# Edge filters in groups of eight tiles, used one group later, with SyncE's stores moved behind the next load

## The chip, the cores and the metric

The kernel runs on one core of one Trainium2 chip. The metric is the device time of one execution in microseconds. The kernel before has a median of 5247.58 us over 3 runs (5245.71 to 5248.98). In the text TensorE is PE in the profile, VectorE is DVE, ScalarE is ACT, GpSimd is POOL and SyncE is SP; PEld is TensorE's loading of weights.

## The reference

A graph network of four layers over 3125 nodes with 128 features and 103125 edges; each layer is preceded by a layer norm and a relu and adds to the node features. Cut to what matters here:

```python
h = jnp.maximum(_layernorm(x, axis=-1), 0.0)
x = x + _L0_gnn_ref(h, ...)        # attention over edges, softmax per source
h = jnp.maximum(_layernorm(x, axis=-1), 0.0)
x = x + _L1_gnn_ref(h, src, dst)   # mean over incoming edges
h = jnp.maximum(_layernorm(x, axis=-1), 0.0)
x = x + _L2_gnn_ref(h, edge_attr_32, edge_weight, edge_index, ...)
h = jnp.maximum(_layernorm(x, axis=-1), 0.0)
x = x + _L3_gnn_ref(h, edge_index, ...)   # attention in 8 heads, two norms

# inside _L2_gnn_ref: the filter of an edge, from its 32 attributes alone
h = x @ w_in + b_in
Wij = ssp(f_ij @ w_f1 + b_f1) @ w_f2 + b_f2        # ssp(v) = softplus(v) - log 2
Wij = Wij * rcut_ij[:, None]                       # edge_weight
agg = jax.ops.segment_sum(h[idx_j] * Wij, idx_i, num_segments=n_atoms)
```

The change concerns `Wij` only. It depends on no node, so the kernel computes it at the very start.

## The kernel before

**Tiles.** The edges lie in 806 tiles of 128, in 31 superblocks of 26 tiles. A superblock has two halves of 14 and 12 tiles (`GK`); each half has a buffer of attributes and one of filter rows.

**The filter loop.** For each superblock every engine runs through a list of groups, `BODY_SUBS`: 4, 4, 4, 2 and 4, 4, 2, 2 tiles, eight groups. A group takes these steps. TensorE transposes the attributes of up to four tiles at once (`attr_T`, L2134); ScalarE copies the result out of PSUM (`attr_copy`, L1005); TensorE multiplies by the first weights, two tiles to a product, since 2 x 64 hidden features fill 128 rows (`attr_hidden`, L2144); ScalarE forms |v|, relu(v), exp(-|v|) and the logarithm (L1025 to L1030); GpSimd adds relu and logarithm (`hidden`, L889), which is the softplus; TensorE puts the bias of the second layer into PSUM (L2153) and adds the products with the second weights (`attr_filter`, L2156); ScalarE copies that out (`filter_copy`, L1014); GpSimd multiplies it by the edge weights into the half's rows (`weighted`, L899); SyncE stores the rows of a whole half (`filter_rows`, L650) to a table in memory and loads the attributes of the half after next (`attributes`, L636 to L643).

**Order of the loop.** Each engine's order is written out by hand. In step n TensorE does the hidden products of group n+1, the transpose of group n+2 and the filter products of group n. ScalarE does the four functions of n, the attribute copy of n+2 and the filter copy of n-1; GpSimd the sum of n and the multiply of n-1. Buffers and PSUM banks alternate by n % 2. SyncE's queue holds, for each half in turn, the load for the next superblock (after `attr_used`, which TensorE raises when it starts the hidden products of the half's last group) and the store of the same half of the superblock before (after `flt_m`, the count of multiplies).

**What runs beside it.** VectorE ranks the edges within 49 classes meanwhile (L1352 to L1357), then needs the offsets of the classes: TensorE forms them (`offsets`, L2115, L2116) after `FLT_RANK` = 12 superblocks of the filter loop. VectorE then works out the places (L1370 to L1400). From superblock `FLT_PLACE` = 23 on TensorE also sorts keys, four times per superblock (`sort_keys`, L2125, 26 products each, 31 sorts in all), with one-hot tables that VectorE builds (`sort_tables`, L1410, L1415, L1420) and a result that it fetches (`sorted_keys`, L1426). After the last sort come the keys, the tables of the layers and the passes over the edges, in which GpSimd also scatters the stored filter rows.

## Time and profile before

| | before |
|---|---|
| median of 3 runs | 5247.58 us |
| profiled execution | 5246.27 us |
| span of its core | 5244.6 us |
| mean granted clock of TensorE | 0.714 |
| busy: PE, PEld, DVE, ACT, POOL | 75%, 57%, 57%, 19%, 27% |

Reading it: the span is what the profiled execution took between its first and last instruction. The busy time is per engine and overlaps; it is an average over stages of different nature. The granted clock is a share of 2.4 GHz, so 0.5 is 1.2 GHz. The lines of the profile that matter most here are those of the first 800 us, which is 6 of the page's 40 slices; there TensorE's row reads 488888 in tenths and its clock 655555.

### The profile page before, as it was taken

The page shows a single profiled execution, that of the slowest core. Times are in us where ns is not written, and L with a number is a line of the kernel's source. Part 1 is how long each engine was busy: PE and PEld are TensorE (multiplying, and loading weights), DVE is VectorE, ACT ScalarE, POOL GpSimd, SP SyncE. Part 2 cuts the span into 40 slices and gives each one's busy share as a digit, 9 for nine tenths or more (in the row PEclk, how much of TensorE's full clock was granted, in tenths as well). Part 3 has the DMA queues.
Part 4 walks back from the last instruction along what each step waited for, and adds up shares of the span by engine and source line. Part 5 has one row for each costly group of instructions (what it writes and reads, how often), then busy time and mean ns, then how long its engine had stood idle before and what let it go on. Part 6 is the DMA issues. An engine that isn't in the chain of part 4 may idle for free.

```text
span 5244.6 us, 105841 instructions
## 1 busy us (share of the span) xinstructions
PE 3956.3 (75%) x34430; PEld 3000.6 (57%) x34464; DVE 2999.5 (57%) x4591; ACT 1002.2 (19%) x2359; POOL 1409.9 (27%) x1443
## 2 busy tenths in 40 slices
PE   4888883577477599996799993666665888888884
PEld 3556662455244477774566762555642577777762
DVE  6859373233333266666533332555534788888885
ACT  3667651000000011112111111000012211111111
POOL 3657565666677666600000000000000000000000
PEclk6555555555555588887677775677675899999996
DMA  2222212455111322210100001222210111111110
GB/s 52 54 56 61 54 47 50 143 182 182 53 34 37 72 80 81 76 42 13 50 0 0 0 0 27 94 89 91 91 40 31 56 60 58 58 58 59 62 40 13
DMA packets 287112, 307.45 MB, mean 59 GB/s; under 512 B 173154, under 2 KB 206692, under 8 KB 287044
## 3 DMA queue, kind: packets, MB, share of 16 engines
q1 hardware_dynamic: 256292, 253.67, 16.3%
q0 software_dynamic: 30752, 52.88, 3.3%
q8 instruction: 43, 0.70, 0.1%
q14 instruction: 25, 0.20, 0.0%
HBM read 239.97 MB, written 66.47 MB: 58 GB/s over the span
## 4 chain that ended last, share of the span: by engine, by line
PE 33%; issue 23%; DVE 8%; DMA 6%; ACT 2%; SPq 2%; DVEq 0%; POOL 0%; POOLq 0%; PEldq 0%; PEld 0%
PE acc L2336 7%; PE small L2303 5%; PE acc L2255 5%; DMA big<-krow_d 5%; PE acc L2289 4%; PE small L2346 3%; DVE big L1211 2%; DVE big L1259 2%; DVE big L1736 1%; PE small L2302 1%; PE acc L2426 1%; PE small L2367 1%; PE acc L2015 1%; PE acc L1984 1%; PE acc L1991 1%
## 5 line engine op out<-in xcount | busy, mean ns | idle before, releaser
L936 POOL DMA_INDIRECT tab_m<-big,idx_a x806 | 894.1, 1109 | 295.6 <-issue 237.9
L971 POOL PARTITION_ALL_REDUCE zall<-zsum x1 | 0.4, 424 | 2898.9 <-DVE zsum L1952 2898.9
L2458 PE MATMUL acc<-big 128*128 x4836 | 621.9, 276 | 0.0
L2458 PEld LDWEIGHTS acc<-big 128*128 128x128 bf16 x4836 | 457.4, 97 | 129.7 <-issue 0.4
L1205 DVE TENSOR_SCALAR big<-big,iota_p 128x1792 bf16<-128x1792 f16 (+1 forms) x403 | 261.0, 674 | 263.1 <-DMA big<-krow_d 253.0
L2336 PE MATMUL acc<-big 128*128 128x128 bf16 x2418 | 357.0, 256 | 32.2 <-issue 30.5
L2303 PE MATMUL small<-big 128*128 128x128 f32 x1612 | 354.2, 355 | 0.0
L2218 PE MATMUL acc<-big 128*128 x1612 | 260.2, 190 | 101.1 <-DVE ed L1513 41.8
L1211 DVE TENSOR_TENSOR big<-iota,s_al 128x5376 bf16<-128x5376 f16 (+1 forms) x62 | 171.0, 2759 | 278.1 <-PE acc L2336 191.3
L2255 PE MATMUL acc<-big 128*128 128x12 bf16 x1612 | 253.7, 190 | 98.0 <-issue 77.7
L2336 PEld LDWEIGHTS acc<-big 128*128 128x128 bf16 x2418 | 238.2, 101 | 156.1 <-issue 42.9
L2303 PEld LDWEIGHTS small<-big 128*128 128x128 f32 x1612 | 307.9, 238 | 22.1
L2289 PE MATMUL acc<-big 128*128 x1612 | 244.3, 221 | 54.2 <-DVE big L1205 49.4
L2367 PE MATMUL small<-big 128*128 (+1 forms) x2418 | 134.5, 217 | 198.3 <-DVE big L1736 138.6
L899 POOL TENSOR_TENSOR big<-hT,big 128x256 f32<-128x256 f32 x248 | 230.3, 929 | 171.5 <-ACT hT L1014 167.5
L2255 PEld LDWEIGHTS acc<-big 128*128 128x128 bf16 x1612 | 169.0, 105 | 183.4 <-issue 91.6
L2218 PEld LDWEIGHTS acc<-big 128*128 128x128 bf16 x1612 | 168.0, 104 | 185.1 <-issue 97.7
L2387 PE MATMUL acc<-big 128*128 128x64 bf16 x4836 | 272.0, 224 | 1.6 <-DVE big L1188 1.6
L2387 PEld LDWEIGHTS acc<-big 128*128 128x128 bf16 x4836 | 244.2, 118 | 16.4 <-issue 1.8
L2475 PE MATMUL small<-big,tabs 128*128 128x128 bf16 x2418 | 180.2, 219 | 92.8 <-DVE tabs L1919 91.7
L1125 ACT ACTIVATE tabs<-acc 128x512 f32<-128x512 f32 x248 | 128.3, 517 | 629.8 <-PE acc L2449 629.8
L2367 PEld LDWEIGHTS small<-big 128*128 128x128 bf16 x2418 | 113.5, 113 | 220.4 <-DVE big L1736 146.1
(314 smaller groups left out, 7490.2 us busy)
## 6 DMA issues: line engine op xcount, KB each, us to landing
big<-krow_d SPq DMA_DIRECT2D x93, 448.0 KB, 4.5
big<-krow_s SPq DMA_DIRECT2D x62, 448.0 KB
big<-krow_s SPq DMA_DIRECT2D x62, 384.0 KB
big<-krow_d SPq DMA_DIRECT2D x62, 384.0 KB, 3.8
tab_lin<-big SPq DMA_DIRECT2D x31, 448.0 KB, 2.5
big<-tab_lin POOLq DMA_DIRECT2D x31, 448.0 KB
big<-tab_m SPq DMA_DIRECT2D x31, 448.0 KB, 3.3
ed<-krow_s SPq DMA_DIRECT2D x31, 448.0 KB, 3.6
```

What stands on the lines that cost most here:

```text
L899: nc.gpsimd.tensor_tensor(mrows[:, b, k0:k0 + k, :], wrows[n % 2][:, 0:k, :], ew[:, bass.ds(i * BODY + (GO[b] + k0), k)].unsqueeze(2).broa ...
L936: nc.gpsimd.indirect_dma_start(tab_m[:, :], bass.IndirectOffsetOnAxis(ap=idx_a[:, b, k:k + 1].bitcast(U32), axis=0), back[b][:, k, :], Non ...
L1205: return nc.vector.tensor_scalar(out, row, iota_p[:, half:half + 1], None, ALU.is_equal)
L1211: return nc.vector.tensor_tensor(hot, split2(iota_2[:, 0:2 * n], 2).unsqueeze(1).broadcast_to(list(hot.shape)), split2(key[:, bass.ds(i * ...
L2218: mm(o, hotT_a[b][w][:, tile], parts_of(slots_a[:, 2 * w * W3:][:, bass.ds(slots[k] * W3, W3)], 0), start=w == 0, stop=False)
L2255: ins = mm(acc_row[:, 2 * w * DEN_W:][:, bass.ds(slots[k] * DEN_W, 3 * H0)], hot[:, k // 2, w * P:(w + 1) * P, k % 2], exp_st[b][:, k, :], ...
L2289: ins = mm(o, hotT_c[b][w][:, k * P:(k + 1) * P], slots_w[:, 2 * w * 3 * WC:][:, bass.ds(slots[k] * (3 * WC), 3 * WC)], start=w == 0, stop ...
L2303: ins = mm(small[:, 0:P], wide_of(b)[0][:, k, :], hotw_c[b][:, k * P:(k + 1) * P], start=False, stop=False)
L2336: ins = mm(acc_row[:, w * P:][:, bass.ds(blocks[k] * P, P)], hots[:, k // 2, w * P:(w + 1) * P, k % 2], hotd[:, k // 2, :, k % 2], start=F ...
L2367: ins = mm(small[:, (k - k0) * F2:(k - k0 + 1) * F2], hotT_e[b][:, k * P:(k + 1) * P], wins[:, bass.ds(i * (3 * F2) + s * F2, F2)], start= ...
L2387: ins = mm(to, hot[:, k // 2, w * P:(w + 1) * P, k % 2], x[:, k, :], start=False, stop=False)
L2458: ins = mm(o, hotT_f[b][w][:, tile], slots_kv[:, 2 * w * 6 * D + part * 2 * D:][:, bass.ds(slots[k] * (6 * D), 2 * D)], start=w == 0 and p ...
```

## The change

Groups have up to eight tiles instead of four: 8, 6 and 8, 4, so four groups per superblock. A group of more than four tiles takes two transposes, side by side in one PSUM bank, and up to four hidden and four filter products; ScalarE's and GpSimd's operations on it are up to 512 elements wide. TensorE does the filter products of group n-1 instead of n in step n, ScalarE the filter copy of n-2, GpSimd the multiply of n-2: two parts stand between the two layers of a group where there was one. Two waits are added for it: GpSimd's sum waits for the filter products of two groups before (`flt_W`), ScalarE's first function for the sum of two groups before (`flt_hid`). The row of second biases is repeated eight instead of four times, so four more small loads and wider row operations (3 x 992 instead of 3 x 736) at the start. `FLT_RANK` is 13 instead of 12. A key sort stands behind each group instead of behind every second. In SyncE's queue the store beside a load is that of the other half, one group later.

The diff, cut to its core:

```diff
-SUBS = [[(0, 4), (4, 4), (8, 4), (12, 2)], [(0, 4), (4, 4), (8, 2), (10, 2)]]
+TSUB = 8
+SUBS = [[(0, 8), (8, 6)], [(0, 8), (8, 4)]]
...
-FLT_RANK, FLT_PLACE, SORTS = 12, 23, 4
+FLT_RANK, FLT_PLACE, SORTS = 13, 23, 4
...
-        ROWS += [("L2_gnn_b_f2", F2)] * SUB
+        ROWS += [("L2_gnn_b_f2", F2)] * TSUB
...
-            with sp.Fori(1, ITERS - 1) as i:
-                for b in range(2):
-
-                    sp.wait_ge(attr_used, i * 2 + (b - 1))
-                    sp.nop(nofuse=True)
-                    attributes(b, i * SE + GO[b] * P, P)
-                    filter_rows(i - 1, b)
...
+            def attributes_of(i, b, edges):
+
+                sp.wait_ge(attr_used, i * 2 + (b - 1))
+                sp.nop(nofuse=True)
+                attributes(b, i * SE + GO[b] * P, edges)
...
+            with sp.Fori(2, ITERS - 1) as i:
+                attributes_of(i, 0, P)
+                filter_rows(i - 2, 1)
+                attributes_of(i, 1, P)
+                filter_rows(i - 1, 0)
...
             def hidden(i, n):
                 k = BODY_SUBS[n][3]
+                pool.wait_ge(flt_W, i * len(BODY_SUBS) + (n + 1))
                 pool.wait_ge(flt_ln, i * len(BODY_SUBS) + (n + 1))
...
                     hidden(i, n)
-                    if n:
-                        weighted(i, n - 1)
+                    if n > 1:
+                        weighted(i, n - 2)
...
+                    act.wait_ge(flt_hid, n1)
                     act.wait_ge(flt_h, n1)
...
-                    if n:
-                        filter_copy(i, n - 1)
+                    if n > 1:
+                        filter_copy(i, n - 2)
...
-                nc.tensor.transpose(acc[0:kn * R, n % 2, 0:P], attrs[:, b, k0 * R:(k0 + kn) * R], ident[:, :])\
-                    .then_inc(flt_T, 1)
+                for j, c in quads(kn):
+                    ins = nc.tensor.transpose(acc[0:c * R, n % 2, j // SUB * P:(j // SUB + 1) * P],
+                                              attrs[:, b, (k0 + j) * R:(k0 + j + c) * R], ident[:, :])
+                ins.then_inc(flt_T, 1)
...
-                    attr_filter(i, n)
-                    if n % 2 and n // 2 < sorts:
-                        sort_keys(i * SORTS + (n // 2 - FLT_PLACE * SORTS), n // 2 % 2)
+                    if n:
+                        attr_filter(i, n - 1)
+                    elif not first:
+                        attr_filter(i - 1, len(BODY_SUBS) - 1)
+                    if n < sorts:
+                        sort_keys(i * SORTS + (n - FLT_PLACE * SORTS), n % 2)
```

TensorE in the loop before, two steps: hidden products of one group, transpose of the next, bias (L2153) and filter products of the group before. L2144 is `attr_hidden`, L2134 `attr_T`, L2156 `attr_filter`.

```order
L2144 MATMUL acc<-va,hT 128x128 x2
L2134 MATMUL acc<-ident,big 64x128
L2153 MATMUL acc<-rows,ones_bf 128x256
L2156 MATMUL acc<-hT,big 128x128 x2
L2140 REGISTER_ALU
L2144 MATMUL acc<-big,hT 128x128
L2133 ISA
L2134 MATMUL acc<-ident,big 128x128
L2153 MATMUL acc<-rows,ones_bf 128x256
L2156 MATMUL acc<-hT,va 128x128 x2
```

And now, two steps again, with L2172 for `attr_hidden`, L2159 for `attr_T`, L2181 and L2184 for `attr_filter`:

```order
L2172 MATMUL acc<-va,hT 128x128 x4
L2159 MATMUL acc<-ident,big 128x128
L2180 REGISTER_ALU
L2181 MATMUL acc<-rows,ones_bf 128x512
L2184 MATMUL acc<-hT,va 128x128 x4
L2166 REGISTER_ALU
L2172 MATMUL acc<-big,hT 128x128 x2
L2157 ISA
L2159 MATMUL acc<-ident,big 128x128 x2
L2181 MATMUL acc<-rows,ones_bf 128x384
L2184 MATMUL acc<-hT,big 128x128 x3
```

The filter products of a step now belong to the group in the same buffer as the step's hidden products (both `va`, then both `big`), that is two groups before, where they were those of the group just before; and four products stand in a row.

SyncE's queue in the loop before: L636 to L643 are loads of attributes, L650 stores of filter rows (896 columns for the first half, 768 for the second).

```order
L636 ISA [waits attr_used]
L636 DMA big<-in_edge_attr_dram 128x14x32
L648 ISA
L650 ISA [waits flt_m]
L650 DMA tab_lin<-big 128x896
L639 ISA [waits attr_used]
L639 DMA big<-in_edge_attr_dram 128x11x32
L643 ISA
L643 DMA big<-in_edge_attr_dram 128x32
L648 REGISTER_ALU
L650 ISA [waits flt_m]
L650 DMA tab_lin<-big 128x768
```

And now, with L643 to L650 for the loads and L657 for the stores:

```order
L643 ISA [waits attr_used]
L643 DMA big<-in_edge_attr_dram 128x14x32
L655 ISA
L657 ISA [waits flt_m]
L657 DMA tab_lin<-big 128x768
L646 ISA [waits attr_used]
L646 DMA big<-in_edge_attr_dram 128x11x32
L650 ISA
L650 DMA big<-in_edge_attr_dram 128x32
L655 ISA
L657 ISA [waits flt_m]
L657 DMA tab_lin<-big 128x896
```

The stores have changed places: behind the load of the first half stands the store of the second half, two superblocks back, and behind the load of the second half that of the first half, one superblock back.

## Rows read from the trace of the kernel before

**Rows 1.** Windows: length, busy PE PEld DVE ACT POOL, clock, DMA, GB/s.
```profile
71.00:343.00 272.00, 227.38 (x821) 162.31 (x822) 193.47 (x243) 182.03 (x578) 169.39 (x191) 0.53 0.21 55
...
525.00:591.00 66.00, 60.61 (x224) 43.32 (x224) 0.22 (x1) 48.59 (x155) 29.91 (x52) 0.53 0.23 64
591.00:799.00 208.00, 173.22 (x1328) 134.29 (x1327) 151.95 (x153) 116.58 (x371) 137.73 (x126) 0.57 0.17 45
```

**Rows 2.** Waits of VectorE, 70 to 800: total, times, longest.
```profile
DVE big L1426 <- PE acc L2125: 96.4, 16, 67.5
...
DVE big L1370 <- PE small L2116: 49.2, 4, 44.5
```

**Rows 3.** Single lines: ns min/median/max, first and last start.
```profile
L1357 DVE TENSOR_TENSOR big<-big x49: 579/870/1042, 71.8 to 301.4; 128x806 f16<-128x806 f16 x49
...
L2115 PE MATMUL acc<-big,before x8: 275/631/1034, 343.2 to 354.6; 128*128 128x496 f32 x6, 128*128 128x31 f32 x2
...
L1410 DVE TENSOR_TENSOR big<-iota,hT x31: 849/862/1153, 514.3 to 782.5; 128x676 f16<-128x676 f16 x31
...
L2125 PEld LDWEIGHTS acc<-big x416: 97/121/153, 591.3 to 794.6; 128*128 128x128 f16 x139
```

**Rows 4.** Timeline of weight loads, one quiet stretch: start, us.
```profile
562.00 0.10 PEld L2153 LDWEIGHTS acc<-rows,ones_bf 3*128 3x128 bf16 x1 [0.22 <-issue]
562.22 0.50 PEld L2156 LDWEIGHTS acc<-hT,va 128*128 128x128 f32 x2
...
568.02 0.97 PEld L2144 LDWEIGHTS acc<-va,hT 128*128 128x128 f32 x4
568.87 0.18 PEld L2134 LDWEIGHTS acc<-ident,big 128*64 128x64 f32 x1
569.43 0.10 PEld L2153 LDWEIGHTS acc<-rows,ones_bf 3*128 3x128 bf16 x1 [0.38 <-issue]
569.76 0.93 PEld L2156 LDWEIGHTS acc<-hT,big 128*128 128x128 f32 x4 [0.22 <-issue]
570.91 0.50 PEld L2144 LDWEIGHTS acc<-big,hT 64*128 64x128 f32 x2 [0.22 <-issue]
```

**Rows 5.** Timeline: seven transposes in a row.
```profile
55.65 1.76 PE L2101 MATMUL acc<-ident,big 128*128 128x128 f32 x7 [6.59 <-DVE exv L1305]
```

**Rows 6.** Groups of GpSimd by form, 530 to 588: busy us, mean ns.
```profile
L889 POOL TENSOR_TENSOR va<-va 128x256 f32<-128x256 f32 x9 | 6.5, 723 | 8.9 <-ACT va L1030 8.9
...
L889 POOL TENSOR_TENSOR big<-big 128x128 f32<-128x128 f32 x6 | 2.7, 452 | 2.7 <-ACT big L1030 2.7
```

**Rows 7.** Waits of TensorE for GpSimd, 70 to 800: total, times, longest.
```profile
PE acc L2156 <- POOL big L889: 67.7, 79, 2.6
...
PE acc L2156 <- POOL va L889: 38.1, 48, 3.0
```

**Rows 8.** Timeline of the start.
```profile
15.97 1.22 SPq L608 DMA_DIRECT2D hT<-in_L_gnn_b_f_dram  x4
...
32.93 0.52 DVE L1291 CAST hT<-hT 3x736 bf16<-3x736 f32 x1
...
40.09 0.53 DVE L1299 CAST rows<-hT 3x736 bf16<-3x736 f32 x1
```

**Rows 9.** Waits of VectorE, 600 to 790: total, times, longest.
```profile
DVE big L1426 <- PE acc L2125: 23.0, 14, 1.9
DVE big L1426 <- PE small L2125: 19.7, 14, 1.4
```

**Rows 10.** Timeline of weight loads around one key sort.
```profile
664.98 1.41 PEld L2125 LDWEIGHTS small<-big 128*128 128x128 f16 x26
666.30 0.95 PEld L2144 LDWEIGHTS acc<-big,hT 128*128 128x128 f32 x4
```

**Rows 11.** One more window, columns as in rows 1.
```profile
681.00:684.40 3.40, 1.39 (x9) 0.83 (x8) 3.40 (x3) 3.13 (x11) 3.11 (x3) 0.94 0.11 44
```

**Rows 12.** Landing of the load of line 636.
```profile
DMA to landing us min/median/max: 3.1/3.1/3.5
```

More of the change, by code:

```diff
@@ L94 @@
 assert TILES == ITERS * BODY and NCLS * CLS == NP and CPC * CLS == CH and BLKS * P == NPX
-assert FLT_PLACE + -(-ITERS // SORTS) == ITERS
+assert FLT_PLACE + -(-ITERS // SORTS) == ITERS and SORTS == len(BODY_SUBS)
 def sub_at(i, n):
@@ L268, in build @@
         mrows = cnt[:, 0:2 * G * F2].rearrange("p (a k f) -> p a k f", a=2, f=F2)
-        attrT, hid, hid_r, hid_e = ([v[:, n * SUB * P:(n + 1) * SUB * P] for v in (va[:, :], vb)] for n in range(4))
+        halves = [Room(v, NP) for v in (va[:, :], vb)]
+        attrT = [h.take(TSUB // SUB * P) for h in halves]
+        hid, hid_r, hid_e = ([h.take(TSUB // 2 * P) for h in halves] for _ in range(3))
         w_f1_pairs, w_f2_pair = (hT[0:rows_, at_:at_ + w_] for rows_, at_, w_ in
@@ L273, in build @@
         r.at = (SUB + 2) * F2
-        wrows = [split2(r.take(SUB * F2), F2) for _ in range(2)]
+        wrows = [split2(r.take(TSUB * F2), F2) for _ in range(2)]
         place_p, place_t, src_c, dst_c = (r.take(TILES, F16) for _ in range(4))
@@ L429, in build @@
             at += width
-        b_f2_sub = rows[:, ROW_N - SUB * F2:]
+        b_f2_sub = rows[:, ROW_N - TSUB * F2:]
         ROW["kv"] = rows[:, O0 + F2 + D:O0 + F2 + 3 * D]
@@ L571, in pairs, with quads @@
             return [(j, min(2, kn - j)) for j in range(0, kn, 2)]
+        def quads(kn):
+            return [(j, min(SUB, kn - j)) for j in range(0, kn, SUB)]
         def hidden_of(v, kn):
@@ L654, in _ @@
                 attributes(b, GO[b] * P, P)
-            with sp.Fori(1, ITERS - 1) as i:
-                for b in range(2):
-                    sp.wait_ge(attr_used, i * 2 + (b - 1))
-                    sp.nop(nofuse=True)
-                    attributes(b, i * SE + GO[b] * P, P)
-                    filter_rows(i - 1, b)
-            for b in range(2):
-                sp.wait_ge(attr_used, (ITERS - 1) * 2 + b - 1)
-                attributes(b, (ITERS - 1) * SE + GO[b] * P, LASTE)
-                filter_rows(ITERS - 2, b)
+            def attributes_of(i, b, edges):
+                sp.wait_ge(attr_used, i * 2 + (b - 1))
+                sp.nop(nofuse=True)
+                attributes(b, i * SE + GO[b] * P, edges)
+            attributes_of(1, 0, P)
+            attributes_of(1, 1, P)
+            filter_rows(0, 0)
+            with sp.Fori(2, ITERS - 1) as i:
[3 more added lines that the diff above has]
+                filter_rows(i - 1, 0)
+            attributes_of(ITERS - 1, 0, LASTE)
+            filter_rows(ITERS - 3, 1)
+            attributes_of(ITERS - 1, 1, LASTE)
+            filter_rows(ITERS - 2, 0)
+            filter_rows(ITERS - 2, 1)
             for b in range(2):
@@ L917, in _ @@
                 filters(i, False)
-            weighted(ITERS - 1, len(BODY_SUBS) - 1)
+            for n in (2, 1):
+                weighted(ITERS - 1, len(BODY_SUBS) - n)
             def fetch(i, b):
@@ L1010, in filter_copy @@
                 n1 = i * len(BODY_SUBS) + (n + 1)
-                act.wait_ge(flt_W, n1)
+                act.wait_ge(flt_W, n1 + 2)
                 act.wait_ge(flt_m, n1)
@@ L1045, in _ @@
             filters(ITERS - 1, False, True)
-            filter_copy(ITERS - 1, len(BODY_SUBS) - 1)
+            for n in (2, 1):
+                filter_copy(ITERS - 1, len(BODY_SUBS) - n)
             stage("krow_cp", krow_sb.rearrange("p b w e -> p b (w e)"), acc[:, 0:IB, 0:2 * P], ACT.Copy)
@@ L2158, in attr_filter, with filters @@
                 ins.then_inc(flt_W, 1)
-            def filters(i, last, sorts=0):
+            def filters(i, first=False, last=False, sorts=0):
                 for n in range(len(BODY_SUBS)):
@@ L2175, in _ @@
             attr_T(0, 1)
-            with pe.Fori(0, FLT_RANK) as i:
-                filters(i, False)
+            pe.sem_inc(flt_W, 2)
+            filters(0, True)
+            with pe.Fori(1, FLT_RANK) as i:
+                filters(i)
             offsets()
             with pe.Fori(FLT_RANK, FLT_PLACE) as i:
-                filters(i, False)
+                filters(i)
             with pe.Fori(FLT_PLACE, ITERS - 1) as i:
-                filters(i, False, SORTS)
-            filters(ITERS - 1, True, ITERS - (ITERS - 1 - FLT_PLACE) * SORTS)
+                filters(i, sorts=SORTS)
+            filters(ITERS - 1, last=True, sorts=ITERS - (ITERS - 1 - FLT_PLACE) * SORTS)
+            attr_filter(ITERS - 1, len(BODY_SUBS) - 1)
             begin(pe, "keys_mm")
```

22 lines of the change are left out of this document (14 added, 8 removed).

## Prediction

> **What bounds the kernel now.** The cores' view gives one core, a span of 5244.6 us and a time of 5246.3 us for the profiled execution, 1.3 us under the median of 5247.6 us. The sum below is a saving; it is taken from 5246.3 us and moved to the median by adding 1.3 us.
>
> Next I read the windows by stage. Everything the change touches lies in the first 800 us, where TensorE runs the loop of edge filters while VectorE ranks, places and sorts the keys. What follows hangs on the last key sort, so a saving there shortens the run one for one. TensorE is busy for 227.38 of the first 272 us, at a granted clock of 0.53, which is nearly all at 1.2 GHz; GpSimd is busy for 169.39 us of them [rows 1].
>
> Then the waits of VectorE. It waits 44.5 us for the class offsets, which TensorE forms only after 12 iterations of the loop, and 67.5 us for the first key sort, which comes in iteration 23 [rows 2]. The single lines place these: the offsets start at 343.2 us, while VectorE's last rank operation starts at 301.4 and ends near 302; the first table operation of the sorts is at 514.3; the sorts run from 591.3 to 794.6 [rows 3]. So TensorE's loop bounds all stages, with VectorE 40 to 65 us ahead of it at two places. One iteration takes (343.2 - 71)/12 = 22.7 us in the first stage. Of it (67.7 + 38.1)/31 = 3.4 us is waiting for GpSimd's hidden sums [rows 7].
>
> **TensorE's own work per iteration.** The quiet timeline gives the prices [rows 4]. Two f32 products of 128 columns take 568.87 - 568.02 = 0.85 us, 0.427 each. A transpose with the gap behind it takes 0.56. A bias product takes 0.33 at 256 columns and 562.22 - 562.00 = 0.22 at 128, so 0.11 per 128 columns, and I take 0.55 for 512 and 0.44 for 384. Before a product over 64 rows 1.15 - 0.85 = 0.30 is lost, and I put as much behind it. A transpose right behind another costs (1.76 - 0.42)/6 = 0.22, with 0.42 for the last one's own length [rows 5].
>
> Before: 13 hidden and 13 filter products 11.1; 8 transposes 4.5; 5 x 0.33 + 3 x 0.22 = 2.3; two such losses at each of the three 64-row groups 1.8; sum 19.7. With 3.4 of waits that is 23.1, against 22.7 measured, so the prices are a little high.
>
> After: the same 26 products 11.1. The groups are 8, 6, 8 and 4 tiles, so four transposes at 0.56 and three at 0.22, 2.9. Bias 0.55 + 0.44 + 0.55 + 0.33 = 1.9. Two losses, 0.6. Sum 16.5; I take 16.6 in the first stage and 16.9 from the offsets to the first sort, where the loop refills once. The removed part is thus 3.1 us of starts and gaps plus 3.4 us of waits.
>
> **Do the waits go?** The hidden sum of a group is now used one group later. Between the two, TensorE has besides what it had before a full product group, and the shortest, of four tiles, is 0.85 + 0.56 + 0.33 + 0.85 = 2.6 us; the longest wait so far was 3.0 and the mean 105.8/127 = 0.8 [rows 7]. Against it stand wider operations: GpSimd's sum takes 452 ns at 128 and 723 ns at 256 columns, so 0.27 per 128, and about 1.26 at 512 [rows 6], 0.54 more. 2.6 covers 0.8 + 0.54 and about as much again on ScalarE; I cost the remaining wait at nothing. Were the cover gone it would be 3.4 again, the upper end. GpSimd has the same columns in 8 instead of 16 instructions; its 169.39/12 = 14.1 us per iteration [rows 1] is still under 16.6, so it does not take over, but it has only 2.5 us in hand.
>
> Two waits are new. GpSimd's sum of group n also waits for the filter products of group n-2, which free its buffer; behind it in the queue stands a multiply, and TensorE's products of group n wait for it. Those products of n-2 follow TensorE's hidden products of n by one or two transposes and take at most 0.55 + 1.71 = 2.3 us, so they end about 3 us behind these, while ScalarE, between its copies, has four dependent functions to run on the same hidden products; ScalarE was busy 182.03/12 = 15.2 us per iteration with 48 instructions [rows 1], of which 25 are left. ScalarE's own new wait is for the sum two groups back, a whole group earlier. I cost both at nothing, at most a few tenths per group; that upper end is in the rival that keeps waits.
>
> **Start.** Four more loads of 3 x 64 cost 1.22 us on SyncE's queue. The chain of ten row operations runs from 32.93 to 40.62, 7.7 us at 736 elements [rows 8]; at 992 it is between nothing and 256/736 = 35% longer; nearly all of it is elements, so +2.5. Together +3.7.
>
> **Rank and offsets.** VectorE ends the ranks at 302.1 + 3.7 = 305.8. Its L1357 takes a median of 870 ns where 579 is the least [rows 3], about 0.3 x 49 = 14 us of delay that I lay to GpSimd's operations. These are half as many, twice as long: between -14 and +14; I take +3, since TensorE ends its 13 iterations early and GpSimd then rests. So 309.
> The Trainium skill (SBUF — State Buffer, Who interferes with whom) says that the pair of ports shared by VectorE and GpSimd goes to whoever starts first for a whole instruction, and the other fully blocks; by it alone, with GpSimd's instruction doubled, the term would be the +14. The row's 870 against 579 agrees with blocking.
> TensorE ends 13 iterations at 71 + 3.7 + 13 x 16.6 = 290.5 and waits here for VectorE: the offsets come at 309 instead of 343.2. That the count went from 12 to 13 costs nothing as long as an iteration is under 18 us.
>
> **To the first sort.** The offsets take TensorE 354.6 + 0.3 - 343.2 = 11.7 us [rows 3]. Then 10 iterations and the first group of iteration 23: 309 + 11.7 + 169 + 3.6 = 493. VectorE has its first table 514.3 - 343.2 = 171.1 us after the offsets and one table (5.4) later, 485.5: no longer 67 us ahead but 8. First sort 493 instead of 591.3: -98.
>
> **Sorts.** 31 sorts, 30 intervals: (793.2 - 591.3)/30 = 6.73 us now. VectorE waits 42.7/28 = 1.5 us in each [rows 9], so its own work is 5.2. After: TensorE 16.6 + 4 x 1.32 [rows 10] = 21.9 per iteration, 5.5 per sort, with steps between 4.8 and 6.2. Two engines within 0.3 us of each other hold each other up in the uneven steps; I take 5.7. 30 x 5.7 = 171, instead of 201.9: -31.
>
> **SyncE.** A store now waits for a multiply that comes two groups behind its sum; the load is freed at the last hidden group of its half, and its next transpose comes two groups later, at least 7 us. Of that, 0.4 of issue and 3.1 of landing [rows 12] are used, and the store ahead holds it by up to 1. No wait.
>
> **Sum.** Last sort at 493 + 171 = 664 instead of 793: -129 us. 5246.3 - 129 = 5117, at the median 5118.
>
> **Rivals.**
> *The waits stay.* The wider ScalarE and GpSimd operations eat the added group, and 2 us per iteration remain: 18.6. Then 13 iterations end at 316, the first sort is at 518, the sorts take 6.1: 701, so -92, 5155. For it: GpSimd's 14.1 busy of 16.6. Against: 2.6 of cover on a mean wait of 0.8.
>
> *VectorE becomes the bound.* At 485.5 its first table is there; 30 x 5.2 puts the last sort at 642: -151, 5096. It needs TensorE faster than by my prices. For it: in one window the clock was granted at 0.94 and the loop's engine was idle for more than half of the 3.4 us [rows 11], that is, its work was done sooner. Against: over the loop the clock stays at 0.53 to 0.57 though TensorE is busy for 84 to 92% [rows 1], so denser work has not raised it.
> The Trainium skill (TensorE: Matmul & The Clock Gate, What's actually happening) says that sustained activity releases the gate; by that the loop, now denser, would go to 2.4 GHz and this rival hold. The rows at 92% busy and 0.53 speak against.
>
> *Slower: the load behind the store.* SyncE's queue is in order, and with the store's multiply later the load of a half might leave only when TensorE already needs it, 3.5 us of landing and issue bare for each half. It turns the sign from (22.7 - 16.6)/2 = 3 us per half on. At 4 us: 24.6 per iteration, offsets at 394, first sort at 655, sorts at 7.5: last at 880, +87, 5334. For it: two more waits on the way. Against: the 7 us above, and the order moves each store behind the next load.
>
> *It does not do what it says.* If the groups fell apart again into pieces of four, time stays at 5252, 4 us for the start. The order shows four products in a row and 512 columns.
>
> **Chances.** Forecast 0.68, waits stay 0.14, VectorE's bound 0.14, slower 0.02, no effect 0.02. Median expectation 5118; its own range 5106 to 5136; with VectorE's floor and part of the staying waits 5096 to 5150. A change under 0.2%, 10 us, could not be told from none. Faster 0.96, same 0.01, slower 0.03.
>
> **What would show it.** Right: offsets near 309 with TensorE waiting ahead of them; the first sort near 493; VectorE's wait for it under 15 us; period 16 to 17 us between; TensorE's waits for GpSimd under 15 us in all; 5.7 per sort; no wait of a transpose for the attribute load but the first. Wrong: offsets after 318 with VectorE waiting; clock well over 0.6 before 650; sorts over 6.2 apart; loads landing on waiting transposes.

## The result, and the profile after

The changed kernel takes 5165.9 us (median of 4 runs, 5162.5 to 5171.0), the kernel before, in the same comparison, 5246.8. The ratio is 0.9845, 95% interval 0.9833 to 0.9857: 81 us faster, where 129 were forecast. 5165.9 lies outside the stated range of 5096 to 5150. The profiled execution took 5170.96 us, 75 less than the profiled one of before.

The page's span and its row of busy time:

```profile
span 5169.3 us, 104005 instructions
PE 3716.3 (72%) x34275; PEld 2850.5 (55%) x34309; DVE 3066.7 (59%) x4591; ACT 883.8 (17%) x1646; POOL 1339.2 (26%) x1195
```

Over the whole span the shares hardly move (TensorE 72%, VectorE 59%, GpSimd 26%), and the mean clock is 0.743 after 0.714. What the change did must be read from the stages.

The single lines that answer to [rows 3] (the rank operation, the offsets' product, the table operation and the key sort's weight loads; columns as there):

```profile
L1381 DVE TENSOR_TENSOR big<-big x49: 578/871/1305, 76.3 to 332.3; 128x806 f16<-128x806 f16 x49
...
L2139 PE MATMUL acc<-big,before x8: 275/859/1196, 333.1 to 346.7; 128*128 128x496 f32 x6, 128*128 128x31 f32 x2
...
L1434 DVE TENSOR_TENSOR big<-iota,hT x31: 854/1133/1918, 527.5 to 697.5; 128x676 f16<-128x676 f16 x31
...
L2149 PEld LDWEIGHTS acc<-big x416: 97/120/126, 531.8 to 704.5; 128*128 128x128 f16 x139
```

| us in the trace | before | forecast | after |
|---|---|---|---|
| first transpose of the loop | 71.4 | 75.1 | 75.9 |
| VectorE ends the ranks | 302.1 | 309 | 332.9 |
| offsets start | 343.2 | 309 | 333.1 |
| first table operation | 514.3 | 480 | 527.5 |
| first sort | 591.3 | 493 | 531.8 |
| distance of two sorts | 6.73 | 5.7 | 5.71 |
| last sort's last weight load (start + 1.3) | 794.6 | 665 | 704.5 |

The last sort comes 90 us sooner. From there to the end it is 4450.0 us in the trace of before and 4464.8 after. That stretch has the same code in every kernel here, and over the traces of the twelve others it lies between 4449 and 4463, so the 15 us of difference are of the size of its own scatter. The profiled execution of after is also the slowest of its four, 5 us over their median. The medians are 81 apart. So of the missing 48 us, 39 lie ahead of the last sort (704.5 for 665), and only these are explained below.

Windows of after (columns as in [rows 1]): most of the ranks' stage, a stretch behind TensorE's 13th iteration, the places' stage, the sorts:

```profile
75.00:238.00 163.00, 132.43 (x825) 102.29 (x826) 141.89 (x136) 145.52 (x327) 152.02 (x100) 0.92 0.41 97
240.00:330.00 90.00, 0.00 (x0) 0.00 (x0) 73.71 (x105) 0.00 (x0) 3.21 (x3) 0.50 0.01 5
348.00:478.00 130.00, 96.27 (x635) 73.51 (x634) 126.47 (x99) 113.93 (x252) 122.95 (x79) 0.99 0.40 95
532.00:706.00 174.00, 126.78 (x1280) 104.31 (x1278) 171.62 (x153) 85.61 (x187) 92.80 (x61) 0.76 0.20 53
```

The same stretches of before, the first and the third:

```profile
75.00:238.00 163.00, 132.48 (x479) 94.36 (x477) 136.25 (x174) 106.31 (x336) 109.34 (x112) 0.52 0.20 53
348.00:478.00 130.00, 109.64 (x408) 76.90 (x408) 120.89 (x122) 86.91 (x276) 84.65 (x92) 0.58 0.22 58
```

Two things are new. TensorE is granted a clock of 0.92 and 0.99 of its 2.4 GHz, where it had 0.52 and 0.58. It is busy for 132.4 us of the first window in both kernels, but issues 825 instructions after and 479 before. And GpSimd is busy for 152.02 of 163 us, where it had 109.34. TensorE then does nothing at all from 240 to 330, while VectorE is still ranking.

The waits of TensorE, 70 to 720 us (engine, tile and line waited at, releaser: total, times, longest):

```profile
PE acc L2139 <- DVEq L1383: 94.8, 1, 94.8
PE acc L2149 <- DVE big L1444: 81.3, 10, 53.1
...
PE acc L2159 <- DMA big<-in_edge_attr_dram: 37.9, 34, 7.4
...
PE acc L2184 <- POOL va L906: 24.2, 27, 2.0
...
PE acc L2184 <- POOL big L906: 3.0, 11, 0.5
```

The first row is TensorE waiting 94.8 us for the end of the ranks; the second holds one wait of 53.1 us for the first sort's tables. VectorE's waits of 44.5 and 67.5 us [rows 2] are gone, so from end to end of these stages VectorE now sets the time. The waits for GpSimd fell from 105.8 us [rows 7] to 27.2. The third row is the one that the prediction said would not be there: 34 waits for the attribute load.

VectorE itself is slower than before. Its groups by line and form of the changed kernel, 75 to 238 us with GpSimd at work (first three rows), and 240 to 330 us with GpSimd at rest (last three); the columns are busy us, mean ns of one, idle before:

```profile
L1377 DVE TENSOR_TENSOR_SCAN big<-big 128x806 f16<-128x806 f16 x28 | 67.8, 2420 | 1.0
L1381 DVE TENSOR_TENSOR big<-big 128x806 f16<-128x806 f16 x27 | 27.2, 1006 | 0.9
L1376 DVE TENSOR_SCALAR big<-big,iota 128x806 f16<-128x806 f16 x27 | 22.8, 844 | 13.5 <-DVE big L1381 13.5
...
L1377 DVE TENSOR_TENSOR_SCAN big<-big 128x806 f16<-128x806 f16 x21 | 38.6, 1837 | 0.7
L1381 DVE TENSOR_TENSOR big<-big 128x806 f16<-128x806 f16 x21 | 12.7, 603 | 0.7
...
L1376 DVE TENSOR_SCALAR big<-big,iota 128x806 f16<-128x806 f16 x21 | 9.5, 453 | 10.5 <-DVE big L1381 10.5
```

The same three operations in the kernel before, 75 to 238 us, with GpSimd at work too:

```profile
L1353 DVE TENSOR_TENSOR_SCAN big<-big 128x806 f16<-128x806 f16 x35 | 65.7, 1876 | 1.2
L1357 DVE TENSOR_TENSOR big<-big 128x806 f16<-128x806 f16 x35 | 28.5, 814 | 1.2
...
L1352 DVE TENSOR_SCALAR big<-big,iota 128x806 f16<-128x806 f16 x34 | 16.1, 474 | 16.9 <-DVE big L1357 16.9
```

L1377 (L1353 before) is the scan, L1381 (L1357) the addition to the ranks, L1376 (L1352) the comparison with the class. A scan of the changed kernel is 2420 ns beside GpSimd's work and 1837 ns without it; beside GpSimd's shorter operations of before it was 1876. One class of the ranks takes 90/21 = 4.3 us in the quiet and (238 - 75)/27 = 6.0 us beside the loop. The places' stage shows the same, 348 to 478 beside the loop (first two) and 478 to 526 in the quiet (last two):

```profile
L1410 DVE SCALAR_TENSOR_TENSOR big<-big 128x806 f32<-128x806 f16 x31 | 53.8, 1737 | 1.1
L1413 DVE TENSOR_TENSOR big<-big 128x806 f32<-128x806 f32 x30 | 46.7, 1557 | 1.0
...
L1410 DVE SCALAR_TENSOR_TENSOR big<-big 128x806 f32<-128x806 f16 x19 | 21.0, 1105 | 0.7
L1413 DVE TENSOR_TENSOR big<-big 128x806 f32<-128x806 f32 x19 | 20.2, 1064 | 0.7
```

How an operation is held can be seen one by one. Timeline of VectorE and GpSimd in one class (start, duration, engine, line):

```profile
150.94 1.16 POOL L916 TENSOR_TENSOR big<-hT,big 128x512 f32<-128x512 f32 x1
151.24 2.56 DVE L1377 TENSOR_TENSOR_SCAN big<-big 128x806 f16<-128x806 f16 x1
152.06 2.25 POOL L906 TENSOR_TENSOR big<-big 128x256 f32<-128x256 f32 x1
...
154.01 0.35 DVE L1379 CAST big<-big 128x31 f16 x1 [0.21 <-DVE big L1377]
154.28 1.25 POOL L916 TENSOR_TENSOR big<-hT,big 128x384 f32<-128x384 f32 x1
```

GpSimd's multiply runs from 150.94 to 152.10. The scan started at 151.24 takes 2.56 us, 0.72 more than in the quiet, and the multiply had 0.86 to go when it started. GpSimd's next sum starts at 152.06 and takes 2.25 us for 256 columns, a width that took 0.72 when nothing held it [rows 6]; the scan ends at 153.80, 1.74 later, and the sum 0.51 after that. So here the scan lost about what the multiply still had to go, and the sum ended only after the scan. The Trainium skill (SBUF — State Buffer, Who interferes with whom) calls the port pair of the two engines an exclusive lock. This piece of the trace agrees with it: 0.86 to go, 0.72 lost.

### The profile page after: what moved, and what is told of

Read it like the earlier page. It is cut to its first block, busy times and chain, and to the rows that moved or that the text cites. A ratio compares the mean times of both kernels' runs of the same rounds, so it can differ in the third digit from the quotient of the medians.

```text
span 5169.3 us, 104005 instructions
## 1 busy us (share of the span) xinstructions
PE 3716.3 (72%) x34275; PEld 2850.5 (55%) x34309; DVE 3066.7 (59%) x4591; ACT 883.8 (17%) x1646; POOL 1339.2 (26%) x1195
## 4 chain that ended last, share of the span: by engine, by line
PE 33%; issue 24%; DVE 8%; DMA 6%; ACT 2%; SPq 2%; DVEq 0%; POOL 0%; POOLq 0%; PEldq 0%; PEld 0%
PE acc L2370 7%; PE small L2337 6%; PE acc L2289 5%; DMA big<-krow_d 5%; PE acc L2323 4%; PE small L2380 4%; DVE big L1235 2%; DVE big L1283 2%; DVE big L1760 1%; PE small L2336 1%; PE acc L2460 1%; PE small L2401 1%; PE acc L2039 1%; PE acc L2008 1%; PE acc L2015 1%
## 5 line engine op out<-in xcount | busy, mean ns | idle before, releaser
L1235 DVE TENSOR_TENSOR big<-iota,s_al 128x5376 bf16<-128x5376 f16 (+1 forms) x62 | 171.1, 2759 | 278.0 <-PE acc L2370 191.4
L2337 PEld LDWEIGHTS small<-big 128*128 128x128 f32 x1612 | 311.7, 240 | 22.8
L1235 DVE TENSOR_TENSOR big<-iota,s_rel 128x3584 bf16<-128x3584 f16 x124 | 234.4, 1890 | 0.0
```

Source lines behind the costliest of these rows:

```text
L1235: return nc.vector.tensor_tensor(hot, split2(iota_2[:, 0:2 * n], 2).unsqueeze(1).broadcast_to(list(hot.shape)), split2(key[:, bass.ds(i * ...
L2337: ins = mm(small[:, 0:P], wide_of(b)[0][:, k, :], hotw_c[b][:, k * P:(k + 1) * P], start=False, stop=False)
```

## The experiments

Each was timed beside the kernel before, whose median was 5249 to 5251 us there and 5246.8 beside the changed kernel; a difference of under 5 us between two experiments is therefore not told from none. Three accounts of the missing 48 us are set against each other. A: VectorE sets the time and is held up by GpSimd's operations, the longer the more. B: it is held up by the share of time that GpSimd works, whatever the length of one operation. C: TensorE's chain (attribute loads, sums that come late) holds the stages.

**GpSimd's operations cut in halves.** Sum and multiply are issued in pieces of at most 256 elements a partition.

```diff
+                for c0 in range(0, cols_, 2 * P):
+                    part = slice(c0, min(cols_, c0 + 2 * P))
+                    ins = nc.gpsimd.tensor_tensor(hid[n % 2][0:rows_, part], hid_r[n % 2][0:rows_, part],
+                                                  hid_e[n % 2][0:rows_, part], ALU.add)
...
+                for j in range(0, k, 4):
```

> The changed kernel with GpSimd's sum and multiply cut into pieces of at most 256 columns, two instructions where there was one of up to 512; nothing else. Theory A: VectorE is now the bound (its ranks end at 333.1 us instead of 302, its first sort is ready at 532 instead of 520, TensorE waits 95 and 53 us for it), because an operation of GpSimd holds VectorE's two-input operations until it ends, so that twice the length holds longer. Then shorter pieces let VectorE's scan come back from a mean of 2.42 us towards 1.90 and the ranks end near 315; the whole would gain 30 to 50 us, about 5125. Theory B: what counts is the share of time in which GpSimd works, not the length of one operation; then the scan stays at 2.3 to 2.5 us and the time within 8 us of 5166, or somewhat over it for the added starts. Theory C: TensorE's waits for the attribute loads (75 us in all) are the bound; no change either.

Measured 5150.3 us, ratio 0.981 (0.979 to 0.983); ranks end at 325.3, first sort 514.9. All 49 scans have a mean of 2.06 us, where those of the changed kernel have 2.17 (the 2.42 above is for the 28 of them beside GpSimd from 75 to 238). That is 15.6 us under the changed kernel, and 7.5 at the ranks' end where 15 or more were expected. Length counts, but for less than half of what A gave it.

**No sum on GpSimd.** TensorE multiplies the relu and the log part one after the other into the same bank; the buffers of both are four instead of two.

```diff
-                pe.wait_ge(flt_hid, n1 + 2)
-                for j, c in pairs(kn):
-                    ins = mm(acc[:, 4 + n % 2, ...], hid[n % 2][...], w_f2_pair[...], start=False, ...)
+                pe.wait_ge(flt_ln, n1)
+                for part in (hid_r, hid_e):
+                    for j, c in pairs(kn):
+                        ins = mm(acc[:, 4 + n % 2, ...], part[n % 4][...], w_f2_pair[...], start=False, ...)
```

> The changed kernel without GpSimd's sum of relu and logarithm: TensorE multiplies both by the second weights and adds in PSUM, so 13 more filter products per superblock on TensorE and half of GpSimd's operations gone; four buffers in place of two for relu and logarithm. Theories A and B both: VectorE's delay by GpSimd (about 49 us in the ranks, 50 in the places, 17 in the sorts, against an undisturbed VectorE) is halved, about 50 us less in all: 5115, with TensorE still early, since it had 95 and 53 us of waiting in hand and gets 13 x 0.21 to 0.43 = 3 to 6 us per superblock of 12 to 14. Theory C, TensorE or its loads are the bound: slower than the changed kernel by up to 31 x 3 = 90 us.

Measured 5086.5 us, ratio 0.969 (0.967 to 0.971): 79 us under the changed kernel, although TensorE has 39 products an iteration instead of 26, and where about 50 were expected. Ranks end at 304.3, first sort 474.1, sorts 5.0 apart. Window and longest wait of TensorE:

```profile
75.00:238.00 163.00, 158.07 (x1160) 134.47 (x1160) 137.41 (x164) 147.94 (x330) 60.71 (x50) 0.96 0.41 100
...
PE acc L2127 <- DVEq L1371: 69.9, 1, 69.9
```

TensorE has 1160 instructions in the window, 158.07 of 163 us busy, at a clock of 0.96, and still waits 69.9 us for VectorE. GpSimd is down to 60.71 us.

**The sum again, but read by nobody.** This was to part A from C, since the kernel without sums also shortens the chain from ScalarE to TensorE.

```diff
+            def unread(i, n):
+                ...
+                nc.gpsimd.tensor_tensor(hidden_of(spare[n % 2], k), hidden_of(hid_r[n % 4], k), hidden_of(hid_e[n % 4], k),
+                                        ALU.add).then_inc(flt_hid, 1)
```

> The kernel in which TensorE multiplies the relu and the log part itself, and GpSimd forms their sum again, into a buffer that nobody reads; ScalarE waits for that sum only four groups later. So GpSimd's work is back and nothing on TensorE depends on it. Theory A (VectorE sets the time, and GpSimd's sums slow VectorE's own operations): ranks end at 325 to 333 us instead of 304, scans of about 2.2 us instead of 1.95, first sort 510 to 532, sorts 5.4 to 5.7 apart, total 5140 to 5166, though no product waits for a sum. Rival C (the gain of taking the sums away lay in the chain of ScalarE, GpSimd and TensorE): ranks stay at 304, sorts 5.0 apart, total 5087 within 8.

Measured 5163.1 us, ratio 0.984 (0.982 to 0.985). Ranks end at 331.8, first sort 530.6, sorts 5.73 apart: the changed kernel's times to within 1.2 us, with TensorE's work that of the kernel without sums.

```profile
75.00:238.00 163.00, 156.91 (x1133) 131.75 (x1134) 141.67 (x137) 144.99 (x322) 152.94 (x99) 0.96 0.39 94
...
PE acc L2140 <- DVEq L1384: 90.5, 1, 90.5
```

TensorE is as busy as there (156.91 against 158.07) and waits 90.5 us. ScalarE (144.99 against 147.94) and the DMA share (0.39 against 0.41) are near it too. What differs is GpSimd's 152.94 against 60.71 us. So the sums cost 5163.1 - 5086.5 = 77 us by being executed beside VectorE, and not by being waited for. C is out.

**Long lag alone.** Groups of four as before; filter products a group later, SyncE's new order and 13 iterations ahead of the offsets as in the change.

```diff
-TSUB = 8
-SUBS = [[(0, 8), (8, 6)], [(0, 8), (8, 4)]]
+TSUB = 4
+SUBS = [[(0, 4), (4, 4), (8, 4), (12, 2)], [(0, 4), (4, 4), (8, 2), (10, 2)]]
```

> The changed kernel with the groups of the kernel before (4, 4, 4, 2 and 4, 4, 2, 2 tiles) but the filter products one group later, the new order of SyncE's queue and 13 superblocks before the offsets. Theory A: GpSimd's operations are short again, so VectorE is held as little per superblock as before (2.2 us in the ranks against 3.8); TensorE needs 19.7 us per superblock at 1.2 GHz by its prices and no longer waits. If its clock stays at 1.2 GHz, TensorE bounds: offsets at 75 + 13 x 19.7 = 331, first sort near 545, last sort near 735, which is 5190 to 5200. If the lag alone raises the clock, VectorE bounds and with short operations the time is 5120 to 5140. Theory B, the share of GpSimd's time: as slow as the changed kernel or slower in either case.

Measured 5148.1 us, ratio 0.980 (0.978 to 0.982), 18 us under the changed kernel. Windows and waits of TensorE:

```profile
75.00:238.00 163.00, 146.46 (x652) 105.22 (x651) 138.61 (x159) 141.72 (x461) 142.01 (x150) 0.75 0.28 72
348.00:478.00 130.00, 116.50 (x437) 83.61 (x436) 126.56 (x101) 98.03 (x309) 129.28 (x103) 0.56 0.24 64
...
PE acc L2182 <- POOL big L906: 32.3, 46, 2.1
PE acc L2182 <- POOL va L906: 31.5, 47, 1.2
...
PE acc L2137 <- DVEq L1381: 20.5, 1, 20.5
```

This lies between the two expectations, 5190 to 5200 and 5120 to 5140, and so does the clock. Here TensorE has the next word in places: its clock was 0.56 from 348 to 478, it waits only 20.5 us for the ranks, and the first sort (525.1) comes 34 us after the first tables (491.1). But VectorE ends the ranks at 317.4 instead of 332.9. The lag alone brings 102 us; the groups of eight on top of it took 18 us back.

**Wide groups alone.** The change with the short lag of before.

```diff
-                    if n:
-                        attr_filter(i, n - 1)
-                    elif not first:
-                        attr_filter(i - 1, len(BODY_SUBS) - 1)
+                    attr_filter(i, n)
...
-                    if n > 1:
-                        weighted(i, n - 2)
+                    if n:
+                        weighted(i, n - 1)
```

> The changed kernel with its groups of eight and SyncE's order, but filter products one group after their hidden products as before (lag undone in TensorE's, ScalarE's and GpSimd's order). Theory A: TensorE waits for ScalarE's four functions and the sum of 1.6 us at each group, 2 us a group over the cover, so a period near 18 to 20 us at a clock of 0.55 to 0.7; offsets 320 to 340 us, first sort 535 to 560, sorts 5.9 to 6.3 apart, total 5185 to 5215. If only GpSimd's work under VectorE counted, offsets 333, first sort 532 and 5166. The clock tells what raised it: with the waits back it should stay under 0.75 if close work raised it.

Measured 5167.7 us, ratio 0.984 (0.982 to 0.985), the changed kernel's time; 5185 to 5215 was expected. What came is the second expectation, that only GpSimd's work beside VectorE counts: offsets 338.4, first sort 535.2, sorts 5.75 apart.

```profile
75.00:238.00 163.00, 118.21 (x588) 96.13 (x588) 140.12 (x147) 104.27 (x234) 97.32 (x72) 0.74 0.28 71
...
PE acc L2178 <- POOL va L905: 123.2, 58, 2.9
...
PE acc L2133 <- DVEq L1377: 35.3, 1, 35.3
```

TensorE waits 128 us for GpSimd (123.2 and 4.8), its 13 iterations end at 303.1 instead of 238.3, and it is still 35.3 us early. Width alone brings 83 us, the lag alone 102, both together 81 to 85: either half of the edit takes TensorE out of the way of the ranks, and done together they speed up an engine that waits. VectorE is no faster for TensorE's slower pace: it ends the ranks at 338.1, later than in the changed kernel.

**SyncE's order undone.** The changed kernel with each store directly behind the load of its own half.

```diff
-                attributes_of(i, 0, P)
-                filter_rows(i - 2, 1)
-                attributes_of(i, 1, P)
-                filter_rows(i - 1, 0)
+                for b in range(2):
+                    attributes_of(i, b, P)
+                    filter_rows(i - 1, b)
```

> The changed kernel with the order of SyncE's queue of the kernel before: beside each load the store of the same half, one superblock back. Theory A: TensorE is not the bound, so even later loads cost nothing: within 8 us of 5166, while TensorE's waits for the attribute loads grow over 75 us. Theory C: the loads bound, and a store that holds them longer costs 30 us or more.

Measured 5216.9 us, ratio 0.994 (0.992 to 0.995), 51 us over the changed kernel. The expectation of A was wrong; in this kernel C holds, and TensorE no longer waits for the ranks. Waits of TensorE:

```profile
PE acc L2153 <- DMA big<-in_edge_attr_dram: 229.1, 56, 7.5
```

Up to the offsets it is 105.6 us at 25 transposes, some 4 us each. That puts the offsets at 353.8, 27 us after the ranks' end (326.9), and the first sort at 585. This is the forecast's rival of the load behind the store; the new order escapes most of it, not all.

**SyncE's order alone**, on the kernel before; the diff is that of the experiment above, turned round.

> The kernel before, with nothing but SyncE's new order (each store one group later than the load beside it). In the trace of before no transpose but the first waits for an attribute load, so theory: same, 5246 to 5255, TensorE's period 22.7 us and offsets near 343. Rival (the new order is a gain by itself, 51 us as in the kernel with the long lag): at or below 5215.

Measured 5247.9 us, ratio 1.000 (0.999 to 1.001); offsets at 344.9, one wait for a load. The order is worth nothing by itself and 51 us under the long lag.

**More iterations ahead of the offsets**, to use TensorE's 95 us of rest: `FLT_RANK` 18 instead of 13.

> The changed kernel with 18 instead of 13 iterations of the filter loop ahead of the class offsets; TensorE used to stand idle there for 95 us, which is room for 5 more at its period of 12 to 13 us. Theory A (VectorE sets the time and each iteration's GpSimd work costs it about 4 to 5 us, wherever it stands): ranks end at 350 to 354, tables 5 x 5 us sooner after the offsets (169 instead of 194), first sort 522 to 530, total 5155 to 5170, no change. Rival (TensorE's idle time before the offsets is what is lost): first sort 30 us or more sooner, total at or below 5140.

Measured 5156.6 us, ratio 0.982 (0.980 to 0.984). TensorE ended its 18 iterations at 299.7; the ranks ended at 351.2, 18.3 later for 5 more iterations, 3.7 each; the tables came 170.5 us after the offsets instead of 194.4, 4.8 less for each iteration that left. First sort 526.2. The rest of 95 us was no loss that could be had back: the load on VectorE moves with the iterations. The median is 9 us lower; 5 of them stand at the last sort (699.3 for 704.5).

**Shorter pieces without the sums.** The kernel without sums, its multiply in pieces of at most four tiles.

```diff
+                for j in range(0, k, 4):
+                    c = min(4, k - j)
```

> The kernel without GpSimd's sums, and its multiply in pieces of at most four tiles. Theory A with length (a long GpSimd operation delays VectorE by more than two halves do): splitting both kinds was worth 7.5 us at the ranks' end and 15 in all; GpSimd is now busy for only a third of the stage, so 3 to 8 us less, 5079 to 5084, ranks at 301 to 303. Theory B (only the share of GpSimd's time counts): 5087 within 3, or up to 5 slower for the added instructions.

Measured 5074.2 us, ratio 0.966 (0.965 to 0.968): 12.3 us less, more than expected. Ranks end at 295.3 instead of 304.3, scans at 1.88 us instead of 1.95. B falls: from 75 to 235 us GpSimd is busy for 80 us where it was for 61, and VectorE is faster.

**Groups of four without the sums.**

> Groups of at most four tiles with the longer lag, and no sums on GpSimd (TensorE multiplies both parts). TensorE then has 13 more products of 0.43 us at 1.2 GHz per iteration, 22 us in all, or near 13 at 2.4 GHz. If the denser work raises the clock, VectorE sets the time: ranks at 300 to 304 us, first sort 470 to 478, sorts 5.0, total 5080 to 5090. If it stays at 0.55 to 0.6 as in the places stage of the lag-only kernel: offsets 345 to 360, first sort 590, sorts 6.5 apart, total near 5230. Best guess between, the clock mostly up: 5100.

Measured 5059.3 us, ratio 0.963 (0.962 to 0.965), 21 us under the lower end of what was expected. The sum's removal and groups of four together:

```profile
75.00:238.00 163.00, 158.23 (x1034) 123.61 (x1034) 135.75 (x175) 156.84 (x529) 75.42 (x86) 0.97 0.33 84
```

TensorE is 158.23 of 163 us busy at a clock of 0.97, where the same groups with the sum had 0.75. Its waits for GpSimd are gone, and its clock is up. Ranks end at 296.8, first sort 459.5, last sort 605.1.

**The same with pieces of two tiles.**

> The kernel without sums and with groups of four, its multiply in pieces of at most two tiles (128 elements a partition) instead of four. If the length of a GpSimd operation still counts at this size: another 3 to 8 us, 5051 to 5056, ranks at 291 to 295. If only its share of time counts, or the pieces' own overhead eats it: 5059 or up to 6 slower, ranks at 297 to 300.

Measured 5050.6 us, ratio 0.962 (0.961 to 0.964), 8.8 us less; ranks end at 291.4, last sort 597.7. The four times of each kernel do not overlap, but the intervals of the two ratios do, so this step is the least certain of the three on length. GpSimd's 200 multiplies in the window 75 to 345 take 776 ns each, 151 us, against 106 us in 121 of up to 256 elements: 42% more time for GpSimd, and VectorE is faster still. This is the fastest kernel of the study, 196 us under the kernel before and 115 under the change.

**The same groups, pieces of four, 16 iterations ahead of the offsets.**

> The kernel without sums and with groups of four, with 16 iterations ahead of the offsets instead of 13 (TensorE waits 30 us there, and an iteration is 14 to 15 us). Theory A: VectorE has the same GpSimd work beside it, earlier; ranks at 300 to 315, tables that much sooner after them, total 5056 to 5064. If TensorE ends its 16 iterations after VectorE ends the ranks, the offsets wait for it and the first sort comes later: 5065 to 5075.

Measured 5065.1 us, ratio 0.964 (0.963 to 0.966), 6 us more than with 13. TensorE ended its iterations at 311.7, 18 us after the ranks (293.7); the first sort came at 466.8 instead of 459.5. The trace is as the second expectation has it. The intervals of the two ratios overlap, so that 16 costs anything is not shown; a gain is not seen. The ranks ended 3 us sooner than with 13 though more of the loop ran beside them, so 3 us at the ranks' end is what two traces can differ by.

## Why the forecast was wrong, step by step

**TensorE's period of 16.6 us: wrong, and not what decided.** It was (238.3 - 75.9)/13 = 12.5 us in the ranks' stage. The forecast held the clock at 1.2 GHz because the loop of before was busy for 84 to 92% at 0.53. Windows of 10 us at the loop's start, after:

```profile
71.00:81.00 10.00, 4.03 (x16) 3.24 (x16) 8.09 (x14) 1.83 (x5) 0.00 (x0) 0.50 0.35 48
81.00:91.00 10.00, 9.53 (x41) 7.25 (x41) 8.48 (x10) 8.12 (x18) 6.58 (x4) 0.55 0.28 44
91.00:101.00 10.00, 9.07 (x61) 6.77 (x59) 8.65 (x9) 9.72 (x23) 8.62 (x8) 1.00 0.27 70
```

In the second window TensorE is busy for 9.53 of 10 us at 0.55, where before had between 6.6 and 9.0 in each of its windows from 71 to 161; from the third on it is at 2.4 GHz, and it stays there in nearly all windows up to 161, though its work, now done faster, fills only 7.1 to 9.1 us of each. The rows at 0.53 told of the loop as it was, with its waits for GpSimd, and nothing of one without them. The Trainium skill (TensorE: Matmul & The Clock Gate, What's actually happening) says that activity releases the gate; the trace agrees, with 0.92 and 0.99 in the two stages, and the forecast had weighed the rule at 0.14.

**The waits for GpSimd go: right in direction**, 105.8 to 27.2 us, not to zero. That GpSimd "has only 2.5 us in hand" per iteration was the warning: at 12.5 us a period it has none, and is busy for 152 of 163 us.

**Start: nearly right**, +4.5 instead of +3.7 us.

**Contention of VectorE with GpSimd: the step that failed.** The term was put at +3 us with bounds of -14 and +14, from L1357 alone. The ranks' end moved by 332.9 - 302.1 = 30.8, of which the start is 4.5: the term is +26. Three things were missed. L1357 was one operation of several: the scan loses 0.58 us beside GpSimd (2420 against 1837), more than L1381's 0.40 and L1376's 0.39. The number of GpSimd's operations beside VectorE was taken as halved, while a faster TensorE drives all 13 iterations in under the ranks; before it was (302 - 71)/22.7 = 10. And an operation of twice the length costs VectorE more, which the step left between -14 and +14.

The traces of six kernels part the last two. In the quiet, 49 classes take 49 x 4.3 = 211 us; what VectorE took beyond that, from the first class to the end of the ranks, is its loss. The period is that of TensorE's loop in this stage.

| kernel | widest GpSimd operation, elements a partition | period, us | iterations beside the ranks | ranks, from and to | loss, us | for each iteration |
|---|---|---|---|---|---|---|
| before | 256 | 22.7 | 10.2 | 68.5, 302.1 | 23 | 2.2 |
| long lag alone | 256 | 17.3 | 13 | 69.9, 317.4 | 37 | 2.8 |
| GpSimd's operations cut | 256 | 14.9 | 13 | 72.7, 325.3 | 42 | 3.2 |
| SyncE's order undone | 512 | 21.4 | 11.7 | 73.1, 326.9 | 43 | 3.7 |
| wide groups alone | 512 | 17.5 | 13 | 72.8, 338.1 | 54 | 4.2 |
| the change | 512 | 12.5 | 13 | 73.0, 332.9 | 49 | 3.8 |

At nearly the same period the wider operations cost 1.4 to 1.5 us more for each iteration (3.7 against 2.2, 4.2 against 2.8). A shorter period brings more iterations beside the ranks; beyond that it has no clear effect where GpSimd's operations are wide (3.7, 4.2, 3.8), and where they are narrow the loss for each iteration rises with it (2.2, 2.8, 3.2), for a reason that stays open. Of the +26, 10 x (3.8 - 2.2) = 16 are the dearer iteration and 3 x 3.8 = 11 the three more of them.

**To the first sort: the same term again.** The forecast had the first table 171.1 us after the offsets, as before. It was 194.4, 23 us more: L1410 and L1413 cost 1737 and 1557 ns; the same two in the same window of before cost 1318 and 1210. Here too number and width are mixed: all 10 iterations between the offsets and the sorts now fall beside VectorE's work, where before it was (514.3 - 354.9)/22.7 = 7. TensorE's part of this step is beside the point, it waits 53 us. The offsets are 24.1 us late, the tables another 23.3, and the first sort follows its table by 4.3 instead of the 12.9 that TensorE was to need: 24.1 + 23.3 - 8.6 = 39 us late.

**Sorts: the number right by luck**, 5.71 for 5.7, the reason not. Two engines nearly equal was the argument; it is VectorE alone, at 171.6 of 174 us busy, its table operation at a median of 1133 ns instead of 862 [rows 3]. Without the sums it is 5.0, in the fastest kernel 4.7.

**SyncE, "no wait": wrong.** 34 waits of TensorE, 37.9 us, 7.4 of them the first. One of them (start, duration, engine, line):

```profile
139.73 1.02 PE L2172 MATMUL acc<-big,hT 128*128 128x128 f32 x6
...
141.99 1.26 POOL L916 TENSOR_TENSOR big<-hT,big 128x384 f32<-128x384 f32 x1
...
143.46 0.36 SPq L657 DMA_DIRECT2D tab_lin<-big  x1
...
144.61 0.40 SPq L643 DMA_DIRECT2D big<-in_edge_attr_dram  x1
...
147.91 0.44 PE L2159 MATMUL acc<-ident,big 128*128 128x128 f32 x2 [1.44 <-DMA big<-in_edge_attr_dram]
```

With the products at 139.73 the half's attributes are free, and the transpose that needs the new ones could go at 147.91 - 1.44 = 146.47, 6.7 us later, near the forecast's "at least 7 us". But the load left only at 144.61, behind the store of 143.46, which waited for the multiply that ended at 143.25. The store ahead held it for nearly 5 us, where the step allowed "up to 1", and the landing took the rest: 1.4 us of wait. It should cost nothing here, for TensorE waits 94.8 and 53.1 us for VectorE anyway. With the order of before it cost 51.

**The rivals.** "VectorE becomes the bound" is what happened, at 5166 and not at the 5096 that it was priced at, because the price used VectorE's speed of before. The rival should have said: if TensorE gets faster, more of GpSimd's work falls beside the ranks, and in operations of twice the length each iteration of it costs VectorE more. The rival of the waits that stay came nearest with its 5155, but what it said did not happen: the waits fell to 27.2 us in all. Sign and cause of the gain (the stages before the last sort) were right; its size was read off the engine that had bounded the kernel.

## What to carry to other kernels

When the bounding engine is made faster, work out anew the time of the engine that is next, with the load that will then fall beside it: its old durations hold for the old load, and a change that makes the neighbour's operations longer changes them even if the total work is the same. Where VectorE bounds a stage, GpSimd's elementwise work beside it is paid for: move it to an engine with time (here TensorE, by a second accumulating product, for 77 us), and issue what must stay in short pieces. A queue in order needs its stores and loads looked at again whenever a lag is changed.

## What the runs showed of the hardware

GpSimd and VectorE held each other up for large parts of an operation: a scan of 806 f16 elements rises from 1.84 to 2.42 us, and GpSimd's sums, groups by form from 75 to 238 us:

```profile
L906 POOL TENSOR_TENSOR va<-va 128x512 f32<-128x512 f32 x26 | 44.2, 1702 | 18.1 <-ACT va L1053 17.9 <-issue 0.2
...
L906 POOL TENSOR_TENSOR big<-big 128x256 f32<-128x256 f32 x12 | 24.6, 2052 | 0.0
```

The sum of 256 columns takes 2052 ns, more than the one of 512 with 1702, and in the timeline above it stands behind the scan; 0.72 was its time undisturbed [rows 6]. Halving GpSimd's pieces lowers VectorE's loss though GpSimd's total time rises: 15.6, 12.3 and 8.8 us in three pairs of kernels, the last the least certain. Which of VectorE's operations are held, and which only because the one ahead was, I did not separate; L1380, a product of two f16 operands, kept 567 ns beside GpSimd and 572 without it.

TensorE's share of busy time did not tell its clock: 132.4 of 163 us busy at 0.52 in one kernel and at 0.92 in the other, and 116.5 of 130 us busy at 0.56 with the long lag alone. Nor did its waits: the wide groups alone had 128 us of waits for GpSimd and a clock of 0.74, the kernel before 105.8 and 0.52. What tips it stays open here.
